# Reordering the second step of each sequence in an attention pipeline on one core

## The edit

On VectorE the split of the compressed rows of batch b+1 is issued ahead of the statistics of batch b-2 (step 0). On ScalarE, in step 1, the first exponentials and the rounding of the projections are issued ahead of the payload `ln2`, and the copy of the values' result ahead of the copy of the turned payload. On TensorE, in step 1, the values are issued ahead of the turning of the payload, and the turning of the attention output moves behind that of the maxima. No instruction is added or taken away, and no wait is changed.

```diff
--- before.py
+++ after.py
@@ -760,8 +760,6 @@
                     back1, back2 = before > 0, before > 1
                     for d in range(NG):
                         n = NG * b + d
-                        if d == 1 and back2:
-                            ln2(b - 2, u, before < 4)
                         if back1 or d >= 2:
 
                             act.wait_ge(pv_ps, n - 1)
@@ -770,15 +768,17 @@
                             act.wait_ge(q_split, n + 3)
                             act.wait_ge(k_split, n + 3)
                             round_qk(n + 3, (d + 3) % NG)
+                        if d == 1 and back2:
+                            ln2(b - 2, u, before < 4)
                         if d == 3 and not last:
                             if back1:
                                 ln1(b + 2, turn_n_ps, b)
                             else:
                                 ln1(2)
+                        if back1 or d > 0:
+                            copy_o(n - 1, (d - 1) % NG, u)
                         if d == 1 and back2:
                             copy_turned(x2_ps, b - 2, x2t, x2_turned)
-                        if back1 or d > 0:
-                            copy_o(n - 1, (d - 1) % NG, u)
                         if d == 0:
                             copy_v(b, not back1)
                         if d == 2 and back1:
@@ -1069,10 +1069,10 @@
                             maxima(n + 2, 1)
                         if more:
                             rows_of_max(n + 2)
+                        if d == 0 and not last:
+                            split_c(b + 1)
                         if d == 0 and back2:
                             ln2_stats()
-                        if d == 0 and not last:
-                            split_c(b + 1)
                         if d == 1 and back1:
                             norm_o(b - 1, 0)
                         if d == 1 and not last:
@@ -1371,12 +1371,6 @@
                             pe.wait_ge(c_split, b + 1 if d == 0 else b + 2)
                             pe.wait_ge(k_split, n + 3)
                             project(n + 3, (d + 3) % NG)
-                        if d == 1 and back2:
-
-                            if last:
-                                pe.wait_ge(v_ready, B)
-                            pe.wait_ge(x2_ready, b - 1)
-                            turn(pay[u], x2_ps)
                         if d == 2 and back1:
                             pe.wait_ge(o_normed, 2 * b - 1)
                             turn_o(1, 1 - u)
@@ -1391,6 +1385,12 @@
 
                                 pe.wait_ge(o_read, n - 1)
                             values(n - 1, (d - 1) % NG)
+                        if d == 1 and back2:
+
+                            if last:
+                                pe.wait_ge(v_ready, B)
+                            pe.wait_ge(x2_ready, b - 1)
+                            turn(pay[u], x2_ps)
                         if d == 3 and back2:
 
                             pe.wait_ge(hot_ready, b - 1)
@@ -1400,13 +1400,6 @@
                         if ahead:
                             pe.wait_ge(max_read, 2 * n + 5)
                             scores(n + 2, (d + 2) % NG, 1)
-                        if d == 1 and back1:
-                            pe.wait_ge(o_read, NG * b)
-                            if back2:
-                                pe.wait_ge(x2_turned, b - 1)
-                            else:
-                                pe.wait_ge(c_split, b + 2)
-                            turn_o(0, 1 - u)
                         if d == 2 and back1:
                             pe.wait_ge(o_normed, 2 * b)
                             turn(on, turn_n_ps)
@@ -1415,6 +1408,13 @@
                             if proj:
                                 pe.wait_ge(q_split, n + 4)
                             turn_max(n + 1, (d + 1) % NG)
+                        if d == 1 and back1:
+                            pe.wait_ge(o_read, NG * b)
+                            if back2:
+                                pe.wait_ge(x2_turned, b - 1)
+                            else:
+                                pe.wait_ge(c_split, b + 2)
+                            turn_o(0, 1 - u)
                         pe.wait_ge(exp_done, 2 * n + 1)
                         scores_t(n, d, 1)
                         if d == 0 and not last:
```

## What the kernel has to compute

```python
h = tok(x, ...)                        # 16 x 250 x 256
xn = layernorm(h)
c_q, c_kv = xn @ W_dq, xn @ W_dkv      # compressed rows, 64 wide
Q, K, V = c_q @ W_uq, c_kv @ W_uk, c_kv @ W_uv   # 16 heads of 16
attn = softmax(causal(Q K^T / 4))
h = h + (attn @ V) @ W_o
x2 = layernorm(h)                      # the payload that is routed
probs = softmax(x2 @ router_w + router_b); top 2 of 8 experts
h = h + sum over the chosen e of gate_e * (gelu(x2 @ w1[e] + b1[e]) @ w2[e] + b2[e])
```

## Where the time went without the edit

| | before |
|---|---|
| median of three runs | 1015.02 us (1014.81 to 1018.6) |
| the profiled execution | 1016.59 us, span 1014.7 us |
| PE busy | 929.0 us (92%) |
| DVE (VectorE) busy | 653.0 us (64%) |
| ACT (ScalarE) busy | 530.0 us (52%) |
| POOL (GpSimd) busy | 242.9 us (24%) |

### One profiled run, no edit

How to read it: one execution, slowest core, us unless ns; L and a number is a source line. 1 busy time by engine, 2 the same in 40 slices (tenths; PEclk the granted TensorE clock), 3 DMA queues, 4 the chain that set the end, 5 groups by cost and what they waited for, 6 DMA issues and landing times. The chain is left out here.

```text
span 1014.7 us, 28191 instructions
## 1 busy us (share of the span) xinstructions
PE 929.0 (92%) x9079; PEld 776.3 (77%) x9080; DVE 653.0 (64%) x1810; ACT 530.0 (52%) x1058; POOL 242.9 (24%) x291
## 2 busy tenths in 40 slices
PE   2999799999998999999998779999999999999996
PEld 2787567777776777777776678889899899889875
DVE  4222677888888888888886545555555555555543
ACT  1232578888787878788876404233233333323331
POOL 4000000022222211122222331233223223224322
PEclk9899799999999999999997879999999999999999
DMA  4122111232223222322232242223223323322310
GB/s 89 54 66 74 32 53 52 74 86 79 90 85 94 82 75 70 92 81 79 82 90 75 73 130 74 48 39 58 47 43 59 48 43 58 49 43 46 45 28 2
DMA packets 70189, 65.56 MB, mean 65 GB/s; under 512 B 19772, under 2 KB 63734, under 8 KB 70006
## 3 DMA queue, kind: packets, MB, share of 16 engines
q1 hardware_dynamic: 51286, 47.30, 17.0%
q0 software_dynamic: 18272, 16.98, 9.7%
q10 hardware_dynamic: 576, 0.56, 0.2%
HBM read 37.87 MB, written 27.73 MB: 65 GB/s over the span
## 5 line engine op out<-in xcount | busy, mean ns | idle before, releaser
L1575 ACT ACTIVATE hg<-ps,b1s 128x256 f32<-128x256 f32 (+1 forms) x312 | 115.5, 452 | 261.6 <-PE ps L1734 261.6
L1734 PE MATMUL ps<-xs,ws 128*128 128x256 bf16 (+1 forms) x1872 | 199.4, 263 | 2.6 <-issue 1.9
L1734 PEld LDWEIGHTS ps<-xs,ws 128*128 x1872 | 171.5, 98 | 26.4 <-issue 4.7
L1749 PE MATMUL ps<-ws,hs 128*128 x1680 | 189.7, 273 | 0.0
L1749 PEld LDWEIGHTS ps<-ws,hs 128*128 128x128 bf16 x1680 | 163.8, 98 | 19.3 <-issue 0.3
L821 POOL TENSOR_TENSOR rstd<-var_e,minus_half 125x2 f32<-125x2 f32 x33 | 25.6, 776 | 439.9 <-DVE var_e L931 439.8
L1691 POOL DMA_INDIRECT out<-yt,target x70 | 113.9, 1628 | 48.1 <-issue 48.1
L671 ACT ACTIVATE p<-ps 125x752 f32<-125x752 f32 x128 | 102.1, 797 | 19.3 <-PE ps L1220 17.8
L1625 DVE CAST hs<-hg 128x1024 bf16<-128x1024 f32 (+1 forms) x78 | 49.9, 640 | 83.4 <-ACT hg L1575 83.1
L687 ACT ACTIVATE qs<-ps 2x500 fp32r<-2x500 f32 x128 | 74.0, 578 | 31.9 <-PE ps L1252 30.1
L1627 DVE TENSOR_TENSOR hs<-hg,hs 128x1024 bf16<-128x1024 f32 (+1 forms) x78 | 87.1, 1116 | 2.7
(11 more groups left out here) (220 smaller groups left out, 1582.7 us busy)
## 6 DMA issues: line engine op xcount, KB each, us to landing
wraw<-in_L_ffn_w SPq DMA_DIRECT2D x128, 128.0 KB
tile_in<-rows SPq DMA_DIRECT2D x31, 272.0 KB, 3.1
h_ln<-acc SPq DMA_DIRECT2D x17, 250.0 KB
acc<-ws SPq DMA_DIRECT2D x16, 250.0 KB
h_new<-acc SPq DMA_DIRECT2D x16, 250.0 KB
out<-h_new SPq DMA_DIRECT2D x16, 250.0 KB
out<-yt,target POOLq DMA_INDIRECT x70, 4.1
tile_in<-rows SPq DMA_DIRECT2D x8, 136.0 KB, 2.1
```

Of the source, the lines that this page charges most:

```text
L1575: ins = act.activation(hg[u][:, j, 0:n * 128], hidden(j)[:, 0:n * 128], ACT.Gelu, bias=b1s[:, bass.ds(e, 1), j])
L1734: mm = pe.matmul(hidden(j)[:, 0:m * 128], w, xs[u][:, c, xp, 0:m * 128], start=n == 0, stop=n == 3 * DC - 1)
L1749: mm = pe.matmul(ps[:, BY + u, t * D:(t + 1) * D], hs[u][:, j, hp, t * 128:(t + 1) * 128], w, start=j == 0 and hp == 0 and wp == 0, stop=j ...
```

## On the chip

Change in run time: +3.6%.

The change made the kernel slower: 1051.99 us, median of four runs (1050.9 to 1056.25), against 1016.13 us for the kernel before, now also the median of four runs (1014.81 to 1018.6). The ratio is 1.0359, with a 95% interval of 1.033 to 1.0389.

What follows compares the result with a forecast made beforehand. It took TensorE and VectorE as nearly full, each waiting for the other, with the wait ending last in step 1 deciding. 13 batches times 1.15 us made 15 us, less one absorbed: 1029 us, range 1019 to 1036.

Steps and rivals of the forecast that it cites:

- The split of the compressed rows does not wait for the statistics: VectorE, step 1: the split waits for ScalarE's rounding, so issued first it still starts at 345.97, after some 1.7 us idle.
- The statistics come 2.4 us later, the payload with them, and TensorE waits at its turning: Step 1: statistics run 346.7 to 348.1, payload comes at about 350.4 instead of 347.98; TensorE, values done, waits to turn it.
- the way to a faster kernel: Step 1: values moved ahead hide the payload's delay, half the 0.94 us wait returns per batch; about 1008 us, chance 0.06.
- A batch grows by 1.15 us through this wait: Step 1: turning and scores, 0.6 us each, follow the late payload; second maxima start at about 351.6 instead of 350.46.
- The earlier rounding gives VectorE its 0.94 us back, but it is not an extra gain: VectorE, step 1: the 0.94 us wait for rounded queries goes, already inside the sum; its own work reaches the maxima at 351.0.
- One microsecond comes off, as something is absorbed: Whole attention loop: one microsecond taken off the 15 us loss of 13 batches for what is absorbed.
- From the statistics to the finished payload the path takes 2.26 us: Step 1, through GpSimd and ScalarE: 345.72 to 347.98 before, the same 2.26 us used for the payload after the change.
- The sum priced the wait at the full clock: TensorE, step 1: the loss counted as 13 times 1.15 us of delay, with no term for a change of clock.

## Afterwards

### Why the prediction had the direction and missed the size

The prediction was 1029 us, with a range of 1019 to 1036; the time was 1052. The main cause of the loss is the order on VectorE: the payload's statistics now wait behind the split of the compressed rows, which cannot start any earlier, so the payload comes later and TensorE stands waiting for it. With that order alone put back, and the new orders on ScalarE and TensorE kept, the kernel took 1019.38 us, 1.0022 times the kernel before. The forecast had this wait and its direction; the step that failed is its price, taken at TensorE's full clock and at the old length of the way from the statistics through GpSimd to the payload (2.26 us, where it took 2.78). The clock alone cost 12.89 us in 12 batches.

What held:

- *The split of the compressed rows does not wait for the statistics.* After the change VectorE stood idle 1.73 us ahead of it ("some 1.7 us" was forecast) and was still released by ScalarE's rounding.
- *The statistics come 2.4 us later, the payload with them, and TensorE waits at its turning.* The statistics now end 2.21 us behind the start of that split, and before they ended 0.25 us ahead of it. TensorE's wait for the payload grew from 0.7 us in all to 24.6 us in 11 batches. So the way to a faster kernel, that the delay is hidden behind the values moved ahead, did not come: with the values done TensorE still waited 2.28 us. (It was put at about 1008 us; half of 0.94 us in each of 13 batches off 1015 us makes 1009.)
- *A batch grows by 1.15 us through this wait.* With the power on GpSimd at its old 0.69 us (the split of the weights moved behind the split of the queries) a batch with the full clock took 29.70 us, against 28.55 before: 1.15 us. That run moves one more VectorE instruction, so the agreement to the last digit is partly luck.
- *The earlier rounding gives VectorE its 0.94 us back, but it is not an extra gain.* That wait disappeared, and a wait of 1.11 us for the scores took its place.
- *One microsecond comes off, as something is absorbed.* With the split of the weights moved, the maxima behind the turning came 5.75 us after the split of the compressed rows, 4.50 before: 1.25 us later. The batch grew by 1.15, so 0.1 us a batch was absorbed, 1.3 us in 13. The prediction gave no source for its one microsecond, so that it was near is luck.

What failed:

- *"From the statistics to the finished payload the path takes 2.26 us."* It took 2.78 us (366.04 to 368.82). The length was taken over from the old place without a look at what VectorE does there. GpSimd's power took 0.69 us for each of the first 13 payloads before; after, it took 1.06 us for the first three of them and 1.21 to 1.23 us for the other ten, because VectorE's split of the expert weights (`split_w`) began 0.00 to 0.17 us ahead of it. In every trace, wherever that split began up to 0.49 us ahead, the power ended 0.54 to 0.59 us after the split's end; one power that began together with it took 0.72 us. With that split moved away it was 0.69 us again, and the batch 0.46 us shorter (29.70 against 30.16). The Trainium skill, page "SBUF — State Buffer", section "SBUF: two separate sides", says that VectorE instructions with two SBUF inputs and GpSimd instructions that read SBUF exclude each other, and that whichever starts first holds the shared port to its end. The traces agree for GpSimd: in the kernel before, where the split was 0.07 to 0.18 us ahead of a power, the power took 1.06 to 1.17 us. They do not for VectorE: where a power in the later step began 0.02 to 0.05 us ahead of that split, it took 0.72 us, and the split beside it took its usual 0.69 to 0.72 us and was not held.
- *The sum priced the wait at the full clock.* That TensorE's clock could answer to the wait was in no term of the sum. Before, the clock was 1.00 in all 12 batches between the first and the thirteenth payload; after, seven of the 12 were below it, down to 0.85, and such a batch took 30.86 to 33.98 us instead of 29.8 to 30.2. In each of the seven the clock fell at the end of the wait for the payload, for some 3.4 us in five of them and some 10 us in two. With the wait filled by 36 small matmuls, every batch had 1.00 and the kernel took 1034.29 us, inside the predicted range.

The account, over the 12 batches between the first and the thirteenth payload: 342.21 us before, 361.13 us after with the wait filled, 374.02 us after. The delay at full clock is 18.92 us (1.6 a batch, of which 1.15 is the wait as forecast and nearly half a microsecond the power), and the clock is 12.89 us. Together they make 31.81 of the 36.3 us by which the span grew. Of the 1.15 us not all needs the new order on VectorE: with the new orders on the other two engines alone a batch took 28.88 us, 0.3 more than before. Counted from split to split of the compressed rows, the same 12 batches are 31.95 us longer, what comes after them 2.69 us, and 1.66 us lie ahead of them, after a stretch in which the two profiled executions had different clocks (0.91 before and 0.86 after, from 60 to 120 us).

Left open: why the clock fell in some batches and not in others. Of two waits of 2.27 and 2.28 us in neighbouring batches, the first was followed by a stretch at 0.50, and the second was not. The filled wait also gave TensorE more work in each batch, so that run does not tell the length of the gap from the share of work around it.

### What to carry to other kernels

Before an instruction is moved ahead of another, read what ends its wait: if that is a third engine, the move only pushes the other one back, together with all that hangs on it. Price the moved chain at its new neighbours and not at its old durations, since a GpSimd instruction of 0.7 us became one of 1.2 behind a VectorE instruction that had begun just ahead of it. And where a move opens an idle gap on TensorE, reckon that it may cost more than its length: here 2.3 us of waiting cost up to 3.8 us more in the same batch.

### What the runs showed of the hardware that was not expected

- Adding work to TensorE made the kernel faster: 36 matmuls of 128 columns, 2.2 us in a batch, brought 1051.99 down to 1034.29 us; 12.89 us of that is the clock in the 12 batches of the account above.
- Waits of 0.96 to 1.05 us a batch left the clock at 1.00 in the whole loop (with VectorE's old order put back); waits of 1.66 to 1.76 us (with the split of the weights moved) were followed by half speed in six of 12 batches, waits of 2.03 to 2.30 us (the change) in seven of 12, and waits of 2.8 to 3.1 us (VectorE's new order in the kernel before) in all.
- The power on GpSimd for 125 x 2 numbers took 0.69 to 0.74 us undisturbed, 1.06 to 1.24 us when VectorE's split of the weights (0.69 us) had begun up to 0.18 us ahead of it, and 0.79 to 0.83 us when it had begun nearly half a microsecond ahead; a few hundredths of a microsecond decided between the first and the second. The split was not slowed when the power began first.
